# A gated delta-rule layer on one core: two block products of the inverse spread over two array quarters each, and the decay mask made by a skewed DMA instead of a GpSimd addition

## The chip, the core and the metric

The kernel runs on one core of a Trainium2 chip. The core has a matrix engine (TensorE, PE in the profile), a vector engine (DVE), an activation engine (ACT), GpSimd (POOL) and SyncE (SP), which here only issues DMAs; ACT issues the weight loads. The metric is the device time of one execution in microseconds (us), lower is better. Everything is float32.

## What is computed

The reference is one decoder block over 2 sequences of 1024 tokens with 256 channels. Its core is a gated delta rule with 16 key heads, each serving 2 value heads:

```
q, k, v = split(silu(causal_conv4(x @ Wqkv)))        # 16 heads of 128 for q and k, 32 for v
beta = sigmoid(x @ Wb);  g = -exp(A_log) * softplus(x @ Wa + dt_bias)
step:  state = state * exp(g_t)
       delta = (v_t - state' k_t) * beta_t
       state = state + k_t delta'
       out_t = state' q_t
x = layernorm(x + (rmsnorm(out) * silu(x @ Wz)) @ Wout)
x = layernorm(x + (x @ (W * scale)' + bias))
```

The kernel doesn't step token by token. It takes 128 tokens at once (an item). Inside an item the recurrence is the solution of a triangular 128x128 system, one for each of the 4 units (2 sequences times 2 value heads). Its matrix holds products k_i k_j times a decay exp(G_i - G_j), where G is the running sum of g, and times 0 where i is on the wrong side of the diagonal. That factor, decay and mask in one, is the tile `dec`.

## The kernel before

There are 128 items (16 heads times 8 chunks of 128 tokens), and one slot of the loop works on several at once: in slot t the projections, the convolutions and the matrix `mp` of item t+3 are made, item t+2's 16x16 diagonal blocks are inverted, item t+1's are joined to 64x64 blocks, and item t gets its last inverse step, its output and the new state. Three slots ahead of the loop fill this pipeline. The order of the instructions on each engine is written by hand, with a semaphore for each product, and the slot is unrolled four times (`r` is t mod 4).

The parts around the change are these.

**The decay mask.** A prologue writes G of all items and units to DRAM (`g_rows`). In each slot SP loads the rows of one item with all 128 partitions reading the same 2 KB (`log_decays`, L252) into `gr`, a ring of two. GpSimd adds a constant matrix that is -1e30 where it must be masked (L993, `gm`), and ACT takes exp(gm - G_j) into `dec` (L690). DVE multiplies it into `mp` (L895).

**The diagonal blocks.** When `mp` of an item is there, SP writes it to DRAM (`m_rows`, L278), and reads the 32 diagonal 16x16 blocks back, one to a partition (`lanes`, L290). GpSimd inverts them by substitution in 28 small steps (L1008 to L1029) and sets `g_blk`. In the next slot SP writes the inverses out (`from_lanes`, L285, two DMAs), and reads them into their places in `tu` with eight DMAs (L298), the placements. Eight more (L305) put zeros over the diagonal blocks in `mp`. SP issues all of it in program order on one queue.

**The products.** In TensorE's order, each slot ends its inverse in small 64x64 products: L425 and L426 (`p_x`), then for the block off the diagonal X2 (M X1) the product L437 (`p_w`), which ACT copies with a minus sign to `wx` (L638), and L454 (`p_xo`), which ACT copies to `uf` (L650). Projections stand between them. Then `units(11, ...)` (L366, `bank<-dl,uf`) multiplies the inverse with the right side; it waits for `a_xo`, for the placements of item t+1 (`blocks_out`) and for others. It is called the y product below. A 64x64 product occupies one quarter of the 128x128 array: input partitions 0 to 63 or 64 to 127, output partitions 0 to 63 or 64 to 127. `quarters` (L391) uses all four, L425 with L426 three, and L437 and L454 one each:

```
for u in range(U):
    last = nc.tensor.matmul(ps[6][HB:P, HB * u:HB * (u + 1)], mp[0:HB, r3, u, 0, HB:P], uf[0:HB, u, P:P + HB],
                            start=True, stop=True)
```

Of the kernel before, what the change touches and what calls it, by code (L numbers as in the profile page):

```python
# [7 lines left out]
F32 = mybir.dt.float32  # L8
# [37 lines left out]
def build(nc, xwin, xtok, wall, wab, dtb, alog, normw, wout, fw, fscale, fbias, const, out):  # L46
    ctx = ExitStack()
    with ctx:
# [43 lines left out]
        gm = sb("gm", [P, U, P])  # L92
# [23 lines left out]
        g_rows = nc.dram_tensor("g_rows", ((ITEMS + AHEAD + 1) * U, P), F32).ap()  # L116
# [11 lines left out]
        def bank(g, a=None, b=None):  # L128
# [8 lines left out]
        in_acc, lanes_in, lanes_via, blocks_out, blocks_via, outs, rows_via, rows_in, zeroed = (  # L137
            sem(n) for n in "in_acc lanes_in lanes_via blocks_out blocks_via outs rows_via rows_in zeroed".split())
# [13 lines left out]
        g_gm, g_blk, g_nkr, g_nk, g_rstd, g_step = (  # L152
            sem("pool_" + n) for n in "gm blk nkr nk rstd step".split())
# [72 lines left out]
        def _(sp):  # L226
# [17 lines left out]

            sp.wait_ge(pre_d, 14)
            sp.dma_start(g_rows[0:ITEMS * U].rearrange("(c p) i -> p c i", p=P), grows).then_inc(rows_via, 16)
            sp.dma_start(g_rows[ITEMS * U:], grows[0:(AHEAD + 1) * U, 0]).then_inc(rows_via, 16)
            sp.wait_ge(rows_via, 32)

            def log_decays(m, ring):  # L250

                sp.dma_start(gr[:, ring], g_rows[bass.ts(m, U)].rearrange("u i -> (u i)").unsqueeze(0).broadcast_to([P, U * P])).then_inc(rows_in, 16)  # L252

            log_decays(0, 0)
            registers = []
            count_step = (4, 16, 1, 16 * NBLK, 16, 32, 1, 1, 16, 16 * NBLK)

            def count_at(t):
                mb = t + 2
                return (4 * (mb + 1), 16 * mb, mb, 16 * NBLK * (mb - 1), 16 * (mb + 1), 32 * mb, t + 1, t + AHEAD, 16 * (t + AHEAD + 1), 16 * NBLK * mb)  # L260

            def body(t, r, cx, loop):
# [4 lines left out]
                (mt_m, lanes_m, solved_m, placed_m, lanes_via_m, via_m, read_m, masked_m, rows_m, zeroed_m) = registers if steady else counts  # L267
                back = steady or mb > 0

                wait(sp, g_gm, masked_m)  # L270
                sp.wait_ge(rows_in, rows_m)
                log_decays(t + AHEAD + 1, r % 2)
# [27 lines left out]
                if steady or mb >= 0:  # L300

                    wait(sp, zeroed, zeroed_m)
                    for p in range(NBLK):
                        own = slice(BLK * p, BLK * (p + 1))
                        sp.dma_start(mp[own, rb, :, 0, own],  # L305
                                     cst[own, C_ZERO:C_ZERO + U * BLK].rearrange("a (u b) -> a u b", u=U)).then_inc(zeroed, 16)
                if steady:
# [8 lines left out]

# [261 lines left out]
        def _(act):  # L578
# [17 lines left out]
            def body(t, r, cx, loop):  # L596
# [40 lines left out]
                if do3:  # L637
                    copy(wx[low], by_unit(part(6, low, 0, 1)), p_w, a_w, m3, -1.0)  # L638
# [471 lines left out]
```

## Time and profile before

| what | value |
|---|---|
| median of 3 runs | 2399.23 us (2399.05 to 2401.52) |
| the profiled execution, its own time | 2400.91 us |
| its span in the trace | 2399.1 us |
| TensorE's granted clock, mean | 0.993 of full speed |
| busy: PE, DVE, ACT, POOL | 96%, 86%, 75%, 71% of the span |
| DMA queue of SP | 402280 packets, 103.76 MB, 19.5% of 16 engines |

The profiled execution took 1.7 us more than the median, and 1.8 us of it lie outside the span. Busy shares are means over the whole span; they say which engine has little idle time, and not what the other engines make it wait for. Of a head's 8 slots the first has no state to multiply with and the last makes no new one; otherwise they are alike.

### The profile page before, as it was taken

The numbers are of one execution on the slowest core, as the hardware profiler recorded it, in microseconds if no ns is written. First come the engines' busy times: TensorE is split into PE (matmuls) and PEld (weight loads), VectorE is DVE, ScalarE is ACT, GpSimd is POOL, SyncE is SP. The second block draws the span as 40 slices with busy tenths as digits, with TensorE's granted clock in tenths as the row PEclk, the third lists the DMA queues.
The fourth block names the chain that finished last, engine by engine and source line by source line (L and its number), as shares of the span: only waits on it lengthen the run. The fifth ranks groups of instructions, "written<-read, shape, count | busy, mean of one in ns | idle before, by whom it ended". The sixth has DMA issues, their size and how long they took to land.

```text
span 2399.1 us, 79610 instructions
## 1 busy us (share of the span) xinstructions
PE 2310.5 (96%) x23662; PEld 1921.4 (80%) x23662; DVE 2057.0 (86%) x5358; ACT 1792.2 (75%) x6170; POOL 1697.1 (71%) x4565
## 2 busy tenths in 40 slices
PE   5899999999999999999999999999999999999996
PEld 4687888878888787888878888888888888888885
DVE  5688888888888888888888888888888888888888
ACT  3577777777777777777777777777777777777772
POOL 1677777777777777777777777777777777777774
PEclk9899999999999999999999999999999999999998
DMA  3221221222112222122222222221212222222121
GB/s 142 46 58 38 45 56 42 59 42 54 43 42 57 44 54 47 39 53 48 52 48 51 43 45 50 50 51 45 56 37 48 53 45 56 42 54 43 41 59 38
DMA packets 406908, 120.91 MB, mean 50 GB/s; under 512 B 307096, under 2 KB 384744, under 8 KB 406632
## 3 DMA queue, kind: packets, MB, share of 16 engines
q1 hardware_dynamic: 402280, 103.76, 19.5%
q10 hardware_dynamic: 4608, 16.91, 2.2%
q8 instruction: 9, 0.15, 0.0%
q14 instruction: 11, 0.09, 0.0%
HBM read 71.35 MB, written 44.90 MB: 48 GB/s over the span
## 4 chain that ended last, share of the span: by engine, by line
PE 82%; ACT 5%; DMA 3%; DVE 3%; SPq 3%; issue 3%; POOL 1%; DVEq 0%; POOLq 0%; ACTq 0%
PE bank L372 17%; PE bank L366 15%; PE bank L378 9%; PE bank L464 9%; PE bank L536 8%; PE bank L507 4%; ACT ys L612 3%; PE bank L391 3%; PE bank L437 3%; PE bank L454 3%; PE bank L521 3%; PE bank L425 3%; PE bank L492 2%; SPq L298 2%; PE bank L528 2%
## 5 line engine op out<-in xcount | busy, mean ns | idle before, releaser
L1025 POOL TENSOR_TENSOR tl<-tl,prod 32x14 f32<-32x14 f32 (+6 forms) x1820 | 524.5, 288 | 142.6
L1021 POOL TENSOR_TENSOR prod<-lanes,tl 32x14 f32<-32x14 f32 (+6 forms) x1820 | 503.8, 277 | 132.5
L372 PE MATMUL bank<-xw,wh 128*128 (+1 forms) x2096 | 521.9, 391 | 18.6 <-issue 10.2
L372 PEld LDWEIGHTS bank<-xw,wh 128*128 128x128 f32 x2096 | 385.7, 190 | 89.7 <-issue 20.0
L799 DVE SCALAR_TENSOR_TENSOR cv<-bank,wh,cv 128x256 f32<-128x256 f32 x786 | 355.9, 480 | 96.6 <-ACT cv L607 90.0
L799 DVE SCALAR_TENSOR_TENSOR ckq<-bank,wh,ckq 128x256 f32<-128x256 f32 x786 | 344.1, 479 | 20.9 <-ACT ckq L607 5.2
L1008 POOL TENSOR_TENSOR tl<-lanes,cst 32x256 f32<-32x256 f32 x130 | 109.2, 840 | 273.5 <-DMA lanes<-m_rows 273.5
L607 ACT ACTIVATE ckq<-bank,wh 128x256 f32<-128x256 f32 x262 | 124.3, 474 | 236.3 <-PE bank L372 236.3
L464 PE MATMUL bank<-xw,wh 128*128 (+1 forms) x1048 | 260.9, 390 | 0.0
L536 PE MATMUL bank<-wo,og 128*128 128x256 f32 x1032 | 245.8, 381 | 7.9 <-DVE os L852 7.0
L378 PE MATMUL bank<-state,kq 128*128 128x256 f32 x896 | 243.4, 394 | 0.0
L895 DVE SCALAR_TENSOR_TENSOR mp<-bank,bp,dec 128x256 f32<-128x256 f32 x524 | 216.5, 475 | 0.0
L612 ACT ACTIVATE uf<-bank 64x256 f32<-64x256 f32 x512 | 194.1, 379 | 29.3 <-PE bank L426 20.8
L536 PEld LDWEIGHTS bank<-wo,og 128*128 128x128 f32 x1032 | 186.1, 190 | 31.9 <-DVE os L852 10.8
L464 PEld LDWEIGHTS bank<-xw,wh 128*128 128x128 f32 x1048 | 187.0, 188 | 30.7
L607 ACT ACTIVATE cv<-bank,wh 128x256 f32<-128x256 f32 x262 | 124.2, 474 | 99.1 <-PE bank L372 96.8
L993 POOL TENSOR_TENSOR gm<-gr,cst 128x512 f32<-128x512 f32 x131 | 166.6, 1271 | 43.0 <-DMA gr<-g_rows 37.5
L694 ACT ACTIVATE os<-os,rstd 128x128 f32<-128x128 f32 x512 | 163.7, 390 | 37.6 <-POOL rstd L1018 37.6
L858 DVE SCALAR_TENSOR_TENSOR state<-state,si,bank 128x128 f32<-128x128 f32 x448 | 125.7, 342 | 61.8 <-PE bank L366 61.8
L378 PEld LDWEIGHTS bank<-state,kq 128*128 128x128 f32 x896 | 152.2, 190 | 20.5
L690 ACT ACTIVATE dec<-gm,si 128x128 f32<-128x128 f32 x524 | 167.0, 399 | 0.0
L1018 POOL TENSOR_TENSOR rstd<-var,mhalf 128x4 f32<-128x4 f32 x128 | 130.5, 1019 | 38.6 <-DVE var L881 37.3
(137 smaller groups left out, 5493.9 us busy)
## 6 DMA issues: line engine op xcount, KB each, us to landing
gr<-g_rows SPq DMA_DIRECT2D x132, 256.0 KB, 3.2
m_rows<-mp SPq DMA_DIRECT2D x130, 256.0 KB
mp<-cst SPq DMA_DIRECT2D x1040, 4.0 KB, 1.8
tu<-from_lanes SPq DMA_DIRECT2D x1032, 8.0 KB, 1.7
wh<-wall ACTq DMA_DIRECT2D x16, 776.0 KB, 4.4
from_lanes<-tl SPq DMA_DIRECT2D x258, 32.0 KB
lanes<-m_rows SPq DMA_DIRECT2D x130, 32.0 KB, 1.9
wo<-wout ACTq DMA_DIRECT2D x16, 256.0 KB, 2.7
```

Source lines behind the costliest of these rows:

```text
L366: last = nc.tensor.matmul(bank(g, U, P)[:, u], left(u), right(u), start=True, stop=True)
L372: last = nc.tensor.matmul(bank(g, NB, WIN), w[:, n, k, :], xw[:, cx, k, :, :], start=k == 0, stop=k == KT - 1)
L378: last = nc.tensor.matmul(bank(g, NB, 2 * P)[:, b], kq[:, r3, b, n, :], state[:, b].rearrange("p v d -> p (v d)"), start=True, stop=True)
L464: last = nc.tensor.matmul(zb[:, v], w[:, 4 + v, k, :], xw[:, cx, k, :, TAPS - 1:WIN], start=k == 0, stop=k == KT - 1)
L536: last = nc.tensor.matmul(bank(22, NB, HID)[:, b], og[:, NV * b + v], wo[:, v, :], start=v == 0, stop=v == NV - 1)
L607: nc.scalar.activation(dst, bank(g, NB, WIN)[:, :, 0:P], ACT.Copy, scale=taps[:, TAPS * n:TAPS * n + 1]).then_inc(a_tap, 1)
L612: nc.scalar.activation(dst, src, ACT.Copy, scale=scale).then_inc(done, 1)
L690: nc.scalar.activation(dec[:, u], gm[:, u], ACT.Exp, bias=si[:, r1, 0, u:u + 1]).then_inc(a_dec, 1)
L799: nc.vector.scalar_tensor_tensor(dst, bank(g, NB, WIN)[:, :, i:i + P], taps[:, TAPS * n + i:TAPS * n + i + 1], dst, ALU.mult, ALU.add).the ...
L895: nc.vector.scalar_tensor_tensor(mp[:, r1, u], bank(20, 4, P)[:, 2 * (u // NV):2 * (u // NV) + 2], bp[:, u:u + 1], bc(dec[:, u], 1, 2), AL ...
L1021: nc.gpsimd.tensor_tensor(part, bc(lanes[:, j, j + 1:], 2, j), bc(tl[:, 0, j, 0:j], 1, n), ALU.mult).then_inc(g_step, 1)
L1025: nc.gpsimd.tensor_tensor(tl[:, 0, j + 1:, 0:j], tl[:, 0, j + 1:, 0:j], part, ALU.subtract).then_inc(g_step, 1)
```

## The change

**Products.** L437's four products are issued in the order units 0, 2, 1, 3. Units 0 and 1 (the first sequence) still write output partitions 64 to 127, units 2 and 3 write 0 to 63. L454's likewise, with the halves exchanged. Both quarters of a pair read the same 64 input partitions. As the results now lie on both halves of the bank, ACT takes two copies of half the width for each instead of one.

**Mask.** The constant that GpSimd added is gone, and so is `gm`. In DRAM a row of `g_rows` is now 256 wide: G, then 128 times -1e30. `to_square` copies, for each unit and each j, the 129 numbers that begin at place j of that row, one behind the other, into `g_square`, DRAM to DRAM. Read back with a pitch of 128, row j then holds -1e30 for i < j and G_i from i = j on. `log_decays` loads these 128x128 squares (512 runs of 512 bytes), and ACT's exponential reads `gr` itself.

**Order.** `log_decays` moves from the head of a slot to its end, behind the zeros, one slot later than before, and `to_square` for the item after stands behind it.

```
@@ -113,7 +112,8 @@
-        g_rows = nc.dram_tensor("g_rows", ((ITEMS + AHEAD + 1) * U, P), F32).ap()
+        g_rows = nc.dram_tensor("g_rows", ((ITEMS + AHEAD + 2) * U, 2 * P), F32).ap()
+        g_square = nc.dram_tensor("g_square", (2, U, P * (P + 1)), F32).ap()
...
@@ -242,34 +242,46 @@
+            sp.wait_ge(in_c, 16 * 4)
+            sp.dma_start(g_rows[0:ITEMS * U, P:].rearrange("(c p) i -> p c i", p=P),
+                         never.unsqueeze(1).broadcast_to([P, ITEMS * U // P, P])).then_inc(rows_via, 16)
+            sp.dma_start(g_rows[ITEMS * U:, P:], never[0:(AHEAD + 2) * U]).then_inc(rows_via, 16)
             sp.wait_ge(pre_d, 14)
-            sp.dma_start(g_rows[0:ITEMS * U].rearrange("(c p) i -> p c i", p=P), grows).then_inc(rows_via, 16)
-            sp.dma_start(g_rows[ITEMS * U:], grows[0:(AHEAD + 1) * U, 0]).then_inc(rows_via, 16)
-            sp.wait_ge(rows_via, 32)
-
-            def log_decays(m, ring):
-
-                sp.dma_start(gr[:, ring], g_rows[bass.ts(m, U)].rearrange("u i -> (u i)").unsqueeze(0).broadcast_to([P, U * P])).then_inc(rows_in, 16)
-
-            log_decays(0, 0)
+            sp.dma_start(g_rows[0:ITEMS * U, 0:P].rearrange("(c p) i -> p c i", p=P), grows).then_inc(rows_via, 16)
+            sp.dma_start(g_rows[ITEMS * U:, 0:P], grows[0:(AHEAD + 2) * U, 0]).then_inc(rows_via, 16)
+            sp.wait_ge(rows_via, 64)
+
+            def to_square(m, ring):
+
+                rows_m = g_rows[bass.ts(m, U)]
+                sp.dma_start(g_square[ring].rearrange("u (j d) -> u j d", j=P),
+                             bass.AP(rows_m.tensor, rows_m.offset, [[2 * P, U], [1, P], [1, P + 1]])).then_inc(squared, 16)
+
+            def log_decays(ring):
+
+                sp.dma_start(gr[:, ring], g_square[ring][:, 0:P * P].rearrange("u (j i) -> j u i", j=P)).then_inc(rows_in, 16)
+
+            to_square(0, 0)
+            to_square(1, 1)
+            sp.wait_ge(squared, 32)
+            log_decays(0)
             registers = []
-            count_step = (4, 16, 1, 16 * NBLK, 16, 32, 1, 1, 16, 16 * NBLK)
+            count_step = (4, 16, 1, 16 * NBLK, 16, 32, 1, 4, 16, 16 * NBLK, 16)
...
                 mb = t + 2
-                return (4 * (mb + 1), 16 * mb, mb, 16 * NBLK * (mb - 1), 16 * (mb + 1), 32 * mb, t + 1, t + AHEAD, 16 * (t + AHEAD + 1), 16 * NBLK * mb)
+                return (4 * (mb + 1), 16 * mb, mb, 16 * NBLK * (mb - 1), 16 * (mb + 1), 32 * mb, t + 1, 4 * (t + AHEAD), 16 * (t + AHEAD + 1),
+                        16 * NBLK * mb, 16 * (t + AHEAD + 2))
...
                     counts = count_at(t)
-                (mt_m, lanes_m, solved_m, placed_m, lanes_via_m, via_m, read_m, masked_m, rows_m, zeroed_m) = registers if steady else counts
+                (mt_m, lanes_m, solved_m, placed_m, lanes_via_m, via_m, read_m, decayed_m, rows_m, zeroed_m,
+                 squared_m) = registers if steady else counts
                 back = steady or mb > 0
-                wait(sp, g_gm, masked_m)
-                sp.wait_ge(rows_in, rows_m)
-                log_decays(t + AHEAD + 1, r % 2)
                 if steady or mb >= 0:
...
@@ -304,6 +316,11 @@
                                      cst[own, C_ZERO:C_ZERO + U * BLK].rearrange("a (u b) -> a u b", u=U)).then_inc(zeroed, 16)
+                sp.wait_ge(rows_in, rows_m)
+                sp.wait_ge(squared, squared_m)
+                wait(sp, a_dec, decayed_m)
+                log_decays(r % 2)
+                to_square(t + AHEAD + 2, (r + 1) % 2)
                 if steady:
...
@@ -433,9 +451,10 @@
                     pe.wait_ge(a_x1, m3 + 1)
-                    for u in range(U):
-                        last = nc.tensor.matmul(ps[6][HB:P, HB * u:HB * (u + 1)], mp[0:HB, r3, u, 0, HB:P], uf[0:HB, u, P:P + HB],
-                                                start=True, stop=True)
+                    for n in range(NV):
+                        for u, o in ((n, halves[1]), (NV + n, halves[0])):
+                            last = nc.tensor.matmul(ps[6][o, HB * n:HB * (n + 1)], mp[0:HB, r3, u, 0, HB:P], uf[0:HB, u, P:P + HB],
+                                                    start=True, stop=True)
                     last.then_inc(p_w, 1)
...
@@ -450,9 +469,10 @@
                     pe.wait_ge(a_xl, m3 + 1)
-                    for u in range(U):
-                        last = nc.tensor.matmul(ps[6][0:HB, HB * (U + u):HB * (U + u + 1)], wx[HB:P, u], uf[HB:P, u, HB:P],
-                                                start=True, stop=True)
+                    for n in range(NV):
+                        for u, o in ((n, halves[0]), (NV + n, halves[1])):
+                            last = nc.tensor.matmul(ps[6][o, HB * (U + n):HB * (U + n + 1)], wx[HB:P, u], uf[HB:P, u, HB:P],
+                                                    start=True, stop=True)
                     last.then_inc(p_xo, 1)
...
@@ -635,7 +655,10 @@
                 if do3:
-                    copy(wx[low], by_unit(part(6, low, 0, 1)), p_w, a_w, m3, -1.0)
+                    act.wait_ge(p_w, m3 + 1)
+                    for n, h in enumerate((low, top)):
+                        last = nc.scalar.activation(wx[low, NV * n:NV * (n + 1)], by_unit(ps[6][h, 0:NV * HB]), ACT.Copy, scale=-1.0)
+                    last.then_inc(a_w, 1)
                 tap0(2, cv[:, :, 0, :], 9, p_v0, d_v)
...
@@ -647,7 +670,10 @@
                     unless_first(act, loop, r, q_scaled)
-                    copy(uf[top, :, HB:P], by_unit(part(6, top, 1, 2)), p_xo, a_xo, m3)
+                    act.wait_ge(p_xo, m3 + 1)
+                    for n, h in enumerate((top, low)):
+                        last = nc.scalar.activation(uf[top, NV * n:NV * (n + 1), HB:P], by_unit(ps[6][h, HB * U:HB * (U + NV)]), ACT.Copy)
+                    last.then_inc(a_xo, 1)
                 act.wait_ge(d_cvk, m1 + 1)
...
@@ -683,11 +709,11 @@
                                              accum_out=sso[:, u:u + 1]).then_inc(a_sso, 1)
-                act.wait_ge(g_gm, m1 + 1)
+                act.wait_ge(rows_in, 16 * (m1 + 1))
                 act.wait_ge(d_si, m1 + 1)
...
                 for u in range(U):
-                    nc.scalar.activation(dec[:, u], gm[:, u], ACT.Exp, bias=si[:, r1, 0, u:u + 1]).then_inc(a_dec, 1)
+                    nc.scalar.activation(dec[:, u], gr[:, (r + 1) % 2, P * u:P * (u + 1)], ACT.Exp, bias=si[:, r1, 0, u:u + 1]).then_inc(a_dec, 1)
                 if do3:
...
@@ -987,11 +1013,6 @@
-                pool.wait_ge(rows_in, 16 * (m1 + 1))
-                wait(pool, a_dec, 4 * m1)
-                wait(pool, a_on, m3 + 1)
-                nc.gpsimd.tensor_tensor(gm[:], gr[:, (r + 1) % 2].rearrange("p (u i) -> p u i", u=U), bc(never, 1, U),
-                                        ALU.add).then_inc(g_gm, 1)
                 if steady or mb >= 0:
...
@@ -1058,7 +1079,7 @@
-    c[:, C_NEG:C_NEG + P] = np.where(i[:, None] > i[None, :], NEVER, 0.0)
+    c[:, C_NEG:C_NEG + P] = NEVER
```

On SP one slot of the loop (r = 2, and the head of the next) stood in this order before. `m_rows` to `mp<-cst` are the DMAs named above, ISA and REGISTER_ALU are the sequencer's arithmetic.

```order
L252 DMA gr<-g_rows 128x512
L278 DMA m_rows<-mp 128x4x128
L285 DMA from_lanes<-tl 4x8x256 x2
L290 DMA lanes<-m_rows 32x16x16
L298 DMA tu<-from_lanes 16x8x16 x8
L305 DMA mp<-cst 16x4x16 x8
L309 ISA x2
L252 ISA
L252 DMA gr<-g_rows 128x512
```

After the change the same stretch reads:

```order
L290 DMA m_rows<-mp 128x4x128
L297 DMA from_lanes<-tl 4x8x256 x2
L302 DMA lanes<-m_rows 32x16x16
L310 DMA tu<-from_lanes 16x8x16 x8
L317 DMA mp<-cst 16x4x16 x8
L262 DMA gr<-g_square 128x4x128
L257 ISA
L257 DMA g_square<-g_rows 512x1x129
L326 ISA x2
```

The load of `gr` stays where it was in time, between the zeros and the next `m_rows`, now ahead of the counters' arithmetic; the copy into `g_square` is a new DMA between it and the next slot's `m_rows`. The copies of the two products on ACT, in one slot, stood so before:

```order
L612 ACTIVATE uf<-bank 64x4x64 x3
L636 ACTIVATE vt<-bank,nk 128x128 x4
L612 ACTIVATE wx<-bank 64x256
L607 ACTIVATE cv<-bank,wh 128x2x128 x2
L644 ISA
L646 ACTIVATE os<-bank,si 128x128 x4
L612 ACTIVATE uf<-bank 64x4x64
```

and now:

```order
L632 ACTIVATE uf<-bank 64x4x64 x3
L656 ACTIVATE vt<-bank,nk 128x128 x4
L660 ACTIVATE wx<-bank 64x128 x2
L627 ACTIVATE cv<-bank,wh 128x2x128 x2
L667 ISA
L669 ACTIVATE os<-bank,si 128x128 x4
L675 ACTIVATE uf<-bank 64x2x64 x2
```

Each of `wx<-bank` and the last `uf<-bank` became two. TensorE has the same instructions in the same places, and GpSimd goes from `nk` (L988) straight to the first step of the inversion (L1008).

## Rows read from the trace of the kernel before

**Rows 1.** Chain that ended last, one slot: start us, us, what
```profile
1239.68 0.20 PE bank L425 x2
...
1240.29 0.01 PE bank L426
...
1241.80 0.60 PE bank L437 x8
...
1244.37 0.60 PE bank L454 x8
...
1253.56 0.62 PE bank L391 x32
```

**Rows 2.** Timeline of SP, same slot (x: DMAs issued)
```profile
1238.07 0.40 SPq L278 DMA_DIRECT2D m_rows<-mp  x1
...
1241.41 3.64 SPq L298 DMA_DIRECT2D tu<-from_lanes  x8
1245.09 5.14 SPq L305 DMA_DIRECT2D mp<-cst  x8
1250.72 0.37 SPq L252 DMA_DIRECT2D gr<-g_rows  x1
1255.78 0.39 SPq L278 DMA_DIRECT2D m_rows<-mp  x1
1256.26 1.35 SPq L285 DMA_DIRECT2D from_lanes<-tl  x2
```

**Rows 3.** Timelines of PE and DVE, same slot
```profile
1246.74 1.05 PE L366 MATMUL bank<-dl,uf 128*128 128x128 f32 x8
...
1254.09 1.65 DVE L895 SCALAR_TENSOR_TENSOR mp<-bank,bp,dec 128x256 f32<-128x256 f32 x4
```

**Rows 4.** Waits, whole span: us in total, times, longest
```profile
PE bank L366 <- DMA tu<-from_lanes: 8.9, 17, 2.4
```

**Rows 5.** Chain that ended last, a slot that waited for placements
```profile
1227.15 1.71 DMA tu<-from_lanes
...
1228.91 1.17 PE bank L366 x8
```

**Rows 6.** Timelines of ACT and POOL, slot of rows 1
```profile
1245.78 0.38 ACT L612 ACTIVATE uf<-bank 64x256 f32<-64x256 f32 x1
...
1242.50 0.84 POOL L1008 TENSOR_TENSOR tl<-lanes,cst 32x256 f32<-32x256 f32 x1 [2.17 <-DMA lanes<-m_rows]
...
1254.98 0.84 POOL L1029 TENSOR_TENSOR tl<-tl,cst 32x256 f32<-32x256 f32 x1
```

**Rows 7.** Groups of instructions: busy us, mean ns of one, idle before
```profile
L993 POOL TENSOR_TENSOR gm<-gr,cst 128x512 f32<-128x512 f32 x131 | 166.6, 1271 | 43.0 <-DMA gr<-g_rows 37.5
...
L657 ACT ACTIVATE zs<-bank 128x512 f32<-128x512 f32 x131 | 78.3, 597 | 54.5 <-PE bank L464 54.5
...
L671 ACT ACTIVATE nn<-bank 128x256 f32<-128x256 f32 x129 | 48.5, 376 | 3.2 <-PE bank L391 3.2
```

**Rows 8.** Stretches: us, busy, TensorE's clock, DMA share, GB/s
```profile
1253.60:1256.60 3.00, 3.00 (x46) 2.67 (x47) 2.97 (x8) 1.32 (x5) 2.61 (x8) 1.00 0.00 0
1256.70:1257.60 0.90, 0.90 (x16) 0.53 (x17) 0.74 (x3) 0.49 (x2) 0.87 (x2) 1.00 0.94 280
1257.75:1258.55 0.80, 0.80 (x18) 0.68 (x13) 0.80 (x4) 0.61 (x3) 0.31 (x1) 1.00 0.19 52
```

**Rows 9.** DMA in tenths, 40 slices of 1250.72:1255.78, then 1255.78:1258
```profile
DMA  0210000033644655344310000000000000000000
...
DMA  0000000000000000259999999999999987413123
```

**Rows 10.** Start of the span: SP, ACT; then a DMA issue, us to landing
```profile
34.63 7.75 SPq L252 DMA_DIRECT2D gr<-g_rows  x3
...
49.01 1.28 ACT L690 ACTIVATE dec<-gm,si 128x128 f32<-128x128 f32 x4
...
gr<-g_rows SPq DMA_DIRECT2D x132, 256.0 KB, 3.2
```

More of the change, by code:

```diff
@@ L91, in build @@
         gr = sb("gr", [P, 2, U * P])
-        gm = sb("gm", [P, U, P])
         dec = sb("dec", [P, U, P])
@@ L136, in build @@
         in_ab, in_x1, in_x2 = sem("in_ab"), sem("in_x1"), sem("in_x2")
-        in_acc, lanes_in, lanes_via, blocks_out, blocks_via, outs, rows_via, rows_in, zeroed = (
-            sem(n) for n in "in_acc lanes_in lanes_via blocks_out blocks_via outs rows_via rows_in zeroed".split())
+        in_acc, lanes_in, lanes_via, blocks_out, blocks_via, outs, rows_via, rows_in, squared, zeroed = (
+            sem(n) for n in "in_acc lanes_in lanes_via blocks_out blocks_via outs rows_via rows_in squared zeroed".split())
         (p_k, p_q, p_v0, p_v1, p_z, p_ks, p_qs, p_n, p_sq, p_x, p_w, p_xo, p_y, p_py,
@@ L150, in build @@
         d_tap = [sem(f"dve_tap_{n}") for n in ("k", "q", "v0", "v1")]
-        g_gm, g_blk, g_nkr, g_nk, g_rstd, g_step = (
-            sem("pool_" + n) for n in "gm blk nkr nk rstd step".split())
+        g_blk, g_nkr, g_nk, g_rstd, g_step = (
+            sem("pool_" + n) for n in "blk nkr nk rstd step".split())
         pre, pre_a, pre_d, pre_p = sem("pre"), sem("pre_act"), sem("pre_dve"), sem("pre_pe")
@@ L315, in _ @@
             slots(sp, body)
+            sp.wait_ge(squared, 16 * (ITEMS + AHEAD + 2))
             sp.wait_ge(lanes_in, 16 * (ITEMS + AHEAD - 1))
@@ L812, in body @@
                     dve.wait_ge(pre_d, 20)
-                    dve.wait_ge(rows_via, 32)
+                    dve.wait_ge(rows_via, 64)
                 if do3:
```

## The prediction

> **What bounds the kernel now.** The page's shares name TensorE (96% busy), so I read one slot of the chain that ended last. From L425 to the last small product TensorE stands in it almost without a break: L437 and L454 take 0.60 us each of the chain [rows 1]. Before I believe in a cut of them I look for what TensorE waits for where the cut lands, and that is the y product (L366, `dl,uf`), for the placements. The waits show it 17 times in the span, 8.9 us in all [rows 4]: once in each head and once more. In the other 111 slots the placements are in time, and the question is by how much.
>
> SP's timeline gives it [rows 2]. The slot is 17.71 us long (1238.07 to 1255.78). SP starts when DVE has finished `mp` (1254.09 + 1.65 = 1255.74 [rows 3], SP at 1255.78). Its eight placements end at 1241.41 + 3.64 = 1245.05; the last began some 0.44 us before, at 1244.61. In a slot that waited, the last placement landed 1.71 us after its issue began, y began 0.05 us later and took 1.17 us [rows 5]. The same here would be y from 1246.37 to 1247.54. It ran from 1246.74 to 1247.79 [rows 3]. So the loop placements, y, `mp`, SP, placements would need 17.71 - 0.25 = 17.46 us by itself. TensorE's own work is only a quarter of a microsecond above it.
>
> **The products.** One quarter takes its eight passes (four float32 products, two passes each) in 0.60 us. L391 does 32 passes on four quarters in 0.62 us, and in L425/L426, 24 passes on three, the last seven steps from about 1239.88 to 1240.29 are 0.058 us apart [rows 1]. Both groups hold quarters that share their input partitions, as the changed ones do. So a quarter costs 0.058 us a step, and two quarters side by side should save four of eight steps: 0.23 us in L437 and 0.23 in L454, 0.46 us a slot, from 17.71 to 17.25. The bounds are 0 (no overlap) and 0.30 (all of it halves). Both groups stand ahead of y, whose floor is 17.46, so 0.25 us of the 0.46 is worth something and 0.21 turns into a wait for placements. In 17 slots the wait is there already and nothing is gained.
>
> **ACT's extra copies.** A copy of 512 columns takes 597 ns and one of 256 takes 376 [rows 7], so 0.86 ns a column and 266 ns for 128. Two of them are 0.53 us where one was 0.38; the upper bound is two at the full 0.38, 0.76. The second pair (`uf`) is the one that y waits for. It started at 1245.78 [rows 6] and ends by 1246.31 if it starts no earlier, just as the placements land (1246.32). Since the projections ahead of it come up to 0.23 us earlier too, I cost it at nothing; at the upper bound and with no earlier start it ends at 1246.54, and takes 0.2 us of the 0.25 back.
>
> **GpSimd.** The addition goes, 1271 ns a slot [rows 7]. It lies ahead of L1008, which then waited 2.17 us for `lanes` [rows 6]. That wait grows to 3.4 us and nothing starts sooner: worth 0. GpSimd's inversion ends at 1254.98 + 0.84 = 1255.82 and SP's `from_lanes` is issued at 1256.26 [rows 2, 6], so 0.44 us is between them; a slot shorter by 0.25 leaves 0.19, and this loop does not bind.
>
> **SP's queue.** The load of `gr` now needs 512 runs of 512 bytes, as `m_rows` does, and `to_square` is new. On SP they cost two issues of 0.4 to 0.7 us behind the zeros, which end at 1250.23, and SP then idled until 1255.78 but for the 0.37 us of the old load [rows 2]: covered. ACT needs `gr` a slot later, in the middle of the next slot, so a load of 3.2 us [rows 10] isn't waited for. The squares are made one slot earlier still.
>
> What isn't covered by itself is the transfer. The queue is used in order, and the next thing on it is `m_rows`, which starts the bound loop. The old load moved data from about 1.0 us after its issue for 14 slices of 0.127 us; from 1253.6 to 1256.6 nothing moved; `m_rows` moves data from 16 slices of 0.0555 us, 0.9 us, after its issue [rows 8, 9]. After the change the load is issued at about 1250.3 and moves data from 1251.3 to 1252.25 (at `m_rows`' pace, 0.95 us), and the square follows at 1252.25. The next `m_rows` would move at 1255.78 + 0.9 - 0.25 = 1256.4. The square has 4.2 us.
>
> How many engines it gets decides. `from_lanes` also has four as its outermost size, and while it moves, the DMA share is 0.19 [rows 8], as of at most four engines of 16. The square's source has four units outermost, so I take four engines with 128 runs of 516 bytes each: 4.2 us is enough at up to 32.5 ns a run. (The Trainium skill, DMA: Bandwidth & Descriptors, section on why a DMA increments its semaphore by 16, has the rule: the outermost sizes of both sides set how many engines share a transfer. The trace agrees.)
>
> No row shows a copy within DRAM. Lower bound: `m_rows`, 280 GB/s at a share of 0.94 of 16 engines for 0.90 us, is 0.94 x 0.90 x 16 us over 492 runs of 512 bytes, 27.5 ns [rows 8], so 3.5 us for the square. Upper bound: the old `gr` load, whose reads all fall on one 2 KB row, took 1.77 us for 8 packets of 2 KB per engine, 55 ns for each 512 bytes [rows 9], 7.1 us. `m_rows` is nearest, in size and in writing DRAM; I take its price with a little on top, under 32 ns, and cost the square at nothing.
>
> **At the start** two squares come before the first load. SP gets there at 34.6 us; 1.0 + 2 x 3.5 us of moving and 3.2 us of the load end at about 42.6 + 3.2 = 45.8, and ACT's first exponential was at 49.01 [rows 10]: nothing. At 55 ns it would be 4 us late, once.
>
> **The sum.** 111 slots x 0.25 us = 28 us off the profiled execution's 2400.9: 2373. It stood 1.7 us above the median, so 2371 us against 2399.2, 1.2% faster.
>
> **Rival 1: the square runs into the next `m_rows` (slower).** Four engines with long lines delay a quarter of `m_rows`, then `from_lanes` on the same engines, so `lanes` and the placements. Nothing absorbs it: the delay moves zeros, load and square along with it, so each slot loses all of (128 x price - 4.2 us). At 34.4 ns the gain of 0.25 us is used up; each nanosecond more is 0.128 us a slot, 16 us in all. For it speaks the margin of 5 ns; that the 516-byte runs begin at multiples of 4 bytes, where every run of `m_rows` begins on a multiple of 512; and that the one load with much overlap in its reads was the slow one. Against it, the four readers ask for much less than those 16 did. At 39 ns, between the two bounds: 5.0 us, a slot of 17.46 + 0.8, so 0.55 x 128 = 70 us slower, 2470. At 55 ns 2.9 us a slot over 17.46, 2.65 x 128 = 340 us, 2740.
>
> The Trainium skill speaks for this rival: DMA: Bandwidth & Descriptors, section on how a descriptor splits into AXI transactions, has reads start on 256-byte boundaries and the bytes ahead cost time. By its beats a run of 516 bytes would cost about a fifth more on average than an aligned one, as my estimate from the page some 33 to 34 ns and 4.3 us, a gain half used up. No row here has such a run.
>
> **Rival 2: the pairs don't overlap,** because both products read the same partitions. Then TensorE needs what it needed, ACT's 0.15 us lies in its waits, and it stays at 2399. Only the three- and four-quarter groups speak against it, and strongly.
>
> **Rival 3: the placements land sooner than in the slots that waited,** so that all 0.46 us counts: 111 x 0.46 = 51 us, 2349. The placements' landing varies by about 0.1 us either way, so I think a part of it possible and the whole not.
>
> **Chances.** Forecast, with a part of rival 3 and of small collisions in it (its own range 2358 to 2392): 0.52. Rival 1 beyond 34.4 ns: 0.38. Rival 2, or a collision that just uses the gain up: 0.07. The rest 0.03. A measurement of this kernel can tell 0.2%, some 5 us. Faster 0.52, same 0.09, slower 0.39. The range is 2358 to 2485: prices up to 40 ns are in it, those above (about 0.1) are not.
>
> **What the next profile would show.** Right: L437's and L454's successors take about 0.37 us of the chain instead of 0.60; the slot is near 17.45 us; y waits for placements in nearly every slot, some 0.1 to 0.2 us; GpSimd waits 3.4 us for `lanes`; a DMA share near 0.25 for 3.5 to 4.2 us behind the load of `gr`, ended before the next `m_rows`. Wrong: SP's wait for `m_rows` ahead of `lanes` grows by more than 0.3 us and y waits over 0.5 us (rival 1), the two groups still take 0.60 us (rival 2), or `dec` waits for `gr`.

## The result and the profile after

| | median us (runs) | ratio to the kernel before, 95% | span us | granted clock |
|---|---|---|---|---|
| before | 2399.58 (2399.05 to 2401.52, 5 runs) | | 2399.1 | 0.993 |
| changed | 2386.27 (2384.6 to 2388.75, 5 runs) | 0.9944 [0.993, 0.9959] | 2382.7 | 0.992 |

The change is 0.56% faster, where 1.2% was forecast: 13 us came of 28. The sign was right and the result lies in the range, but 15 us of the forecast gain are missing. The spans are those of the profiled executions; that of the changed kernel took 2384.6 us, 1.7 under its median.

The chain that ended last, one slot of the changed kernel (L310, L384, L456, L474 and L484 are now what L298, L366, L437, L454 and L464 were; start, us, what), answers to [rows 1, 5]:

```profile
1237.84 0.43 SPq L310
1238.27 0.04 issue
1238.31 1.63 DMA tu<-from_lanes
1239.94 0.04 issue
1239.99 1.17 PE bank L384 x8
...
1252.88 0.38 PE bank L456 x8
1253.26 1.97 PE bank L390 x8
1255.23 0.38 PE bank L474 x8
1255.61 1.49 PE bank L484 x6
```

Each of the two changed groups takes 0.38 us of the chain instead of 0.60: 0.22 us apiece, where the prediction worked out 0.23. In this slot the chain's y product starts 0.04 us behind a transfer. The slot is not a usual one, though: it is the one behind a load of `wo`, called w below.

Waits of the whole span (us in total, times, longest), against [rows 4, 6]:

```profile
POOL tl L1029 <- DMA lanes<-m_rows: 459.6, 130, 7.4
...
PEld bank L384 <- DMA tu<-from_lanes: 68.4, 128, 4.7
...
PE bank L384 <- DMA tu<-from_lanes: 20.5, 36, 4.3
```

TensorE's weight load for y is now late in every one of the 128 slots, where before it was in 17 (15.8 us), and y itself is late in 36 slots instead of 17. GpSimd waits 3.5 us a slot (459.6 over 130), as foretold. But the name behind the arrow is only that of the last of several semaphores, and the experiments show that it is in part the wrong one.

Groups (busy us, mean ns of one, idle before), against [rows 7]:

```profile
L675 ACT ACTIVATE uf<-bank 64x128 f32<-64x128 f32 x256 | 69.6, 272 | 1.5
...
L660 ACT ACTIVATE wx<-bank 64x128 f32<-64x128 f32 x256 | 69.2, 270 | 4.6
...
L474 PE MATMUL bank<-uf,wx 64*64 64x64 f32 x1024 | 57.4, 231 | 0.0
L456 PE MATMUL bank<-uf,mp 64*64 64x64 f32 x1024 | 57.4, 230 | 0.0
```

ACT's small copy takes 272 ns, estimated at 266. A single pass takes hardly longer when two run side by side (230 ns, 224 before); the busy time of all 1024 passes of a group fell, from 86 us to 57.4.

SP's timeline of one slot, against [rows 2], and the DMA engines' busy share in tenths over 40 slices of 1208.5 to 1216.5, against [rows 9]:

```profile
1208.52 0.52 SPq L262 DMA_DIRECT2D gr<-g_square  x1
1209.27 0.71 SPq L257 DMA_DIRECT2D g_square<-g_rows  x1
1213.63 0.38 SPq L290 DMA_DIRECT2D m_rows<-mp  x1
1214.13 1.30 SPq L297 DMA_DIRECT2D from_lanes<-tl  x2
```

```profile
DMA  1002003648974112222222323333336999932122
```

This reads as the prediction asked: the load of `gr` (the 9 in slice 11, 1210.5), then some 16 slices of 0.2 us at 2 to 3 tenths, the square on four of 16 engines, then the nines of `m_rows` from about 1214.6. In the trace's DMA records its 516-byte packets take 32.6 ns each on the mean, and from the first to the last of a square 4.0 us pass (nine in ten between 3.80 and 4.21). The square isn't over before `m_rows` begins: its last packet ends 1.2 us behind the issue of `m_rows`, whose first packet moves at 0.93, so the two overlap, by 0.26 us on the mean and in 110 of the 113 slots looked at below.

One slot in eight looks different: the one in which ACT issues the 256 KB load of `wo`. First SP, then ACT's queue:

```profile
1226.19 0.52 SPq L262 DMA_DIRECT2D gr<-g_square  x1
1227.13 0.73 SPq L257 DMA_DIRECT2D g_square<-g_rows  x1
1231.39 0.39 SPq L290 DMA_DIRECT2D m_rows<-mp  x1
1231.88 1.29 SPq L297 DMA_DIRECT2D from_lanes<-tl  x2
1234.46 0.33 SPq L302 DMA_DIRECT2D lanes<-m_rows  x1
```

```profile
1229.83 0.35 ACTq L644 DMA_DIRECT2D wo<-wout  x1
```

Both share the engines with the square, and `lanes` is issued 3.07 us behind `m_rows` (1234.46 - 1231.39; `lanes` reads what `m_rows` writes and waits for it). The mean over the 16 such slots is 3.20; before it was 2.33 in every slot.

For the experiments I took the slot's length (from one issue of `m_rows` to the next) out of SP's timeline, for the 113 slots from the seventeenth issue of `m_rows` on, and averaged by the slot's place among the eight of a head (us; w: the slot behind the load of `wo`; h: the head's first slot, in which y waited before):

| | w | 2 | 3 | 4 | 5 | 6 | 7 | h | all | time us |
|---|---|---|---|---|---|---|---|---|---|---|
| before | 17.70 | 17.73 | 17.72 | 17.92 | 17.64 | 17.73 | 17.61 | 17.59 | 17.70 | 2399.6 |
| changed | 17.93 | 17.49 | 17.54 | 17.59 | 17.51 | 17.49 | 17.43 | 17.44 | 17.55 | 2386.3 |
| e1 | 17.53 | 17.49 | 17.52 | 17.63 | 17.50 | 17.53 | 17.42 | 17.64 | 17.53 | 2377.8 |
| e2 | 17.92 | 17.71 | 17.72 | 17.91 | 17.64 | 17.73 | 17.61 | 17.42 | 17.71 | 2405.3 |
| e3 | 17.51 | 17.51 | 17.51 | 17.60 | 17.48 | 17.49 | 17.40 | 17.48 | 17.50 | 2374.1 |
| e5 | 17.50 | 17.49 | 17.48 | 17.61 | 17.46 | 17.50 | 17.40 | 17.14 | 17.45 | 2367.2 |
| e7 | 17.64 | 17.70 | 17.70 | 17.89 | 17.63 | 17.69 | 17.64 | 17.56 | 17.68 | 2397.8 |
| e8 | 18.87 | 17.94 | 17.92 | 17.89 | 18.02 | 17.92 | 17.59 | 18.14 | 18.03 | 2449.5 |
| e11 | 17.45 | 17.30 | 17.27 | 17.37 | 17.26 | 17.26 | 17.17 | 17.13 | 17.28 | 2346.4 |
| e13 | 17.48 | 17.43 | 17.42 | 17.58 | 17.43 | 17.42 | 17.32 | 17.61 | 17.46 | 2370.0 |

The changed kernel is slow in the slot w alone. In the slots 2 to 7 it stands where e1 does, 0.2 us below before and not 0.25.

The same slots show what y starts behind. In the 85 slots of kinds 2 to 7, y of the changed kernel starts within 0.06 us of the last placement's landing in 25; in the other 60 it starts 0.30 to 0.35 us behind the end of ACT's copies of `uf`. In e1 the placements hold y in 46 of the 85. So two things end at nearly the same time, and the later one counts.

### The profile page after: what moved, and what is told of

It is laid out like the page before. It is cut to its first block, busy times and chain, and to the rows that moved or that the text cites. A ratio compares the mean times of both kernels' runs of the same rounds, so it can differ in the third digit from the quotient of the medians.

```text
span 2382.7 us, 79838 instructions
## 1 busy us (share of the span) xinstructions
PE 2279.3 (96%) x23662; PEld 1856.7 (78%) x23662; DVE 2053.4 (86%) x5358; ACT 1829.5 (77%) x6426; POOL 1522.0 (64%) x4434
## 4 chain that ended last, share of the span: by engine, by line
PE 67%; DMA 8%; SPq 7%; DVE 5%; ACT 5%; issue 5%; POOL 3%; DVEq 0%; POOLq 0%; ACTq 0%
PE bank L384 16%; PE bank L390 14%; PE bank L396 7%; PE bank L484 7%; PE bank L556 6%; SPq L310 5%; DMA from_lanes<-tl 4%; ACT ys L632 3%; PE bank L527 3%; DMA tu<-from_lanes 3%; PE bank L512 2%; PE bank L409 2%; PE bank L541 2%; DVE mp L921 2%; PE bank L443 2%
## 5 line engine op out<-in xcount | busy, mean ns | idle before, releaser
L1029 POOL TENSOR_TENSOR tl<-lanes,cst 32x256 f32<-32x256 f32 x130 | 109.1, 839 | 459.6 <-DMA lanes<-m_rows 459.6
L484 PE MATMUL bank<-xw,wh 128*128 (+1 forms) x1048 | 260.9, 390 | 0.0
L484 PEld LDWEIGHTS bank<-xw,wh 128*128 128x128 f32 x1048 | 187.0, 188 | 30.6
L384 PEld LDWEIGHTS bank<-dl,uf 128*128 128x128 f32 x1024 | 124.7, 192 | 68.4 <-DMA tu<-from_lanes 68.4
L384 PE MATMUL bank<-dl,uf 128*128 128x128 f32 x1024 | 147.2, 287 | 21.1 <-DMA tu<-from_lanes 20.5
L716 ACT ACTIVATE dec<-gr,si 128x128 f32<-128x128 f32 x524 | 167.0, 399 | 0.0
L632 ACT ACTIVATE uf<-bank 64x256 f32<-64x256 f32 x384 | 145.4, 379 | 27.4 <-PE bank L444 21.1
```

What stands on the lines that cost most here:

```text
L384: last = nc.tensor.matmul(bank(g, U, P)[:, u], left(u), right(u), start=True, stop=True)
L484: last = nc.tensor.matmul(zb[:, v], w[:, 4 + v, k, :], xw[:, cx, k, :, TAPS - 1:WIN], start=k == 0, stop=k == KT - 1)
L632: nc.scalar.activation(dst, src, ACT.Copy, scale=scale).then_inc(done, 1)
L716: nc.scalar.activation(dec[:, u], gr[:, (r + 1) % 2, P * u:P * (u + 1)], ACT.Exp, bias=si[:, r1, 0, u:u + 1]).then_inc(a_dec, 1)
```

## The experiments

All times are medians, with the ratio to the kernel before in the same session and its interval. The cuts of code leave out the semaphore increments and mark other gaps with dots.

| kernel | us | ratio |
|---|---|---|
| e1 products alone | 2377.84 | 0.9903 [0.9888, 0.9918] |
| e2 mask alone | 2405.27 | 1.0023 [1.0014, 1.0032] |
| e3 changed, square on 16 engines | 2374.07 | 0.9895 [0.988, 0.991] |
| e4 changed, `wo` load of 2 KB | 2377.57 | 0.9907 [0.9892, 0.9922] |
| e5 e3 + one `from_lanes` transfer | 2367.15 | 0.9863 [0.9848, 0.9878] |
| e6 before + one `from_lanes` transfer | 2392.25 | 0.9967 [0.9955, 0.9979] |
| e7 second group and its copies alone | 2397.81 | 0.9992 [0.9983, 1.0001] |
| e8 changed + 64 runs more | 2449.53 | 1.0208 [1.0192, 1.0223] |
| e9 e5 + wait on the copy last | 2349.86 | 0.9795 [0.9782, 0.9808] |
| e10 e7 + wait on the copy last | 2380.98 | 0.9924 [0.991, 0.9938] |
| e11 e5 + copies of `uf` early | 2346.41 | 0.9779 [0.9766, 0.9792] |
| e12 e9 and e11 together | 2345.86 | 0.9776 [0.9763, 0.979] |
| e13 e1 + copies of `uf` early | 2369.98 | 0.9876 [0.9861, 0.9891] |
| e14 e3 + copies of `uf` early | 2369.23 | 0.9873 [0.9858, 0.9888] |
| e15 before + copy of `uf` early | 2399.7 | 1.0001 [0.9992, 1.001] |

**e1 and e2: one part each.** e1 is the kernel before with the two products and their copies changed; e2 is the changed kernel with these taken back.

> The kernel before with the two products on two quarters each and ACT's split copies; mask by the addition, as before. Theory 1 (placements bound the slot at 17.46 us, the square's collisions took the rest): about 2371 us, 28 us under before, y waiting in nearly every slot. Theory 2 (the forecast of the products was itself too high, for ACT's copies or the landing): about 2386 us like the whole change.

> The whole change without its products part: the square, the load of it, no addition. Theory 1: TensorE sets the slots at 17.7 us, so most collisions are covered and only the slot behind the output weights' load loses some 0.2 us and the filling of the pipeline 3 us: 2402 to 2406 us. Theory 2 (the mask part costs nothing by itself): 2399 us.

The products alone save 22 us, the mask alone costs 5 to 6. So both parts miss: the products by 6 us of 28, and the mask, costed at nothing, costs 8.4 beside them (2386.3 against 2377.8). By the slots of e2 the mask loses 0.22 us in w and gains 0.17 in h, and the rest is lost while the pipeline fills, ahead of the fourth `m_rows` (108.11 us, before 104.64).

**e3: the square with its columns outermost.** The same copy, cut over all engines.

```diff
-sp.dma_start(g_square[ring].rearrange("u (j d) -> u j d", j=P),
-             bass.AP(..., [[2 * P, U], [1, P], [1, P + 1]]))
+sp.dma_start(g_square[ring].rearrange("u (j d) -> j u d", j=P),
+             bass.AP(..., [[1, P], [2 * P, U], [1, P + 1]]))
```

> The changed kernel with the square's copy written with j outermost (128) instead of the unit (4). Same runs of 516 bytes. Theory 1: 16 engines instead of four, the copy takes about 1 us instead of 3.9, the collisions go, about 2372 to 2376 us. Theory 2 (what is lost comes from DRAM traffic or from SP's added issues, not from four engines' long lines): 2386 us.

12 us come back. By the spans it is 2382.7 - 2371.7 = 11.0 us, of which the 126 slots that follow the pipeline's start hold 6.6 (2212.7 against 2206.1), and the start nearly all of the rest: the fourth `m_rows` was issued at 107.28 us in the changed kernel, at 102.92 here and at 104.64 before. That number varies among kernels of one kind: 102.36 to 105.29 in the six whose square is on 16 engines, 102.92 to 105.11 in the seven without a square, 107.28 to 108.21 in the three with this square on four. So the square on four engines costs some 3 to 4 us there, and of this pair's 4.4 a part is chance. In the slots all of it is the slot w, 17.93 against 17.51, 16 times 0.42. The copy itself now moves for 2.3 us instead of 4.0, and ends 0.6 us ahead of the next issue of `m_rows` instead of 1.2 behind it. SP's waits ahead of `lanes`, the changed kernel, then e3:

```profile
SPq L302 <- DMA m_rows<-mp: 107.7, 129, 3.1
SPq L310 <- DMA from_lanes<-tl: 46.3, 128, 1.1
```

```profile
SPq L310 <- DMA from_lanes<-tl: 73.9, 127, 1.0
SPq L302 <- DMA m_rows<-mp: 65.5, 129, 1.9
```

With the four-engine square `m_rows` is late in the other slots too, by some 0.15 us, but there SP waits less for `from_lanes` in the next step, and the first placement is issued 3.30 us behind `m_rows` in the changed kernel, 3.33 here. That is why these slots cost nothing.

**e4: a small load of `wo`.** It loads 2 KB of 256 and leaves the rest of `wo` as it was, so the output projection is another.

```diff
-act.dma_start(wo[:], wout[loop[0]])
+act.dma_start(wo[:, 0, 0:4], wout[loop[0]][:, 0, 0:4])
```

> The changed kernel, with the load of a head's output weights cut from 256 KB to 2 KB (the first head's weights then serve nearly all heads, so the output is another). Theory 1: the first slot behind it in each head loses its 0.45 us, 16 x 0.45 = 7 us, so about 2379 us. Rival (the delay of that slot comes from the head's change itself, which has no state in the slot before): 2386 us.

8.7 us come back and the slot w falls to 17.46. So it is the meeting of square, `wo` and `m_rows` that costs, in one slot of eight: the load of `wo` without a square costs nothing either (e1, 17.53).

**e5 and e6: the placements sooner.** The two `from_lanes` transfers are one; e6 does it in the kernel before.

```diff
-for h in range(2):
-    sp.dma_start(from_lanes[:, h].rearrange("p u a b -> u p (a b)"), tl[:, h]...)
+sp.dma_start(from_lanes.rearrange("h u p a b -> (u p) h (a b)"), tl[:]...)
```

> The changed kernel with j outermost in the square, and the two from_lanes DMAs made one (another layout in DRAM), so that the placements can begin some 0.5 us sooner after mp. Nothing else differs. Theory 1 (placements bound the slot at 17.46 to 17.5 us, TensorE's own 17.25 is next): about 17.25 to 17.3 us a slot, 2374 - 113 x 0.22 = 2349 to 2354 us. Rival (another loop, through ACT's copies or DVE, holds the slot at 17.5 us): 2374 us.

> The same one from_lanes DMA in the kernel before, nothing else. Theory 1: TensorE sets 7 of 8 slots there, so only the 17 waits of 8.9 us in all can go: 2392 to 2397 us. If placements bound more than that: well below 2390 us.

The placements' last issue ends 6.54 us behind `m_rows` instead of 6.95, and only the slot h gained (17.14; 17.13 in e6). All others stayed within 0.03 us of e3. This speaks against my theory as it stood: if the placements were the bound, 0.4 us sooner had to show in each slot. Something else held y at the same place. The timelines of ACT and TensorE in e5:

```profile
1246.33 1.14 ACT L668 ACTIVATE os<-bank,si 128x128 f32<-128x128 f32 x4
1247.33 0.55 ACT L674 ACTIVATE uf<-bank 64x128 f32<-64x128 f32 x2
```

```profile
1246.23 1.99 PE L483 MATMUL bank<-xw,wh 128*128 x8
1248.19 1.13 PE L383 MATMUL bank<-dl,uf 128*128 128x128 f32 x8
```

The copies of `uf` end at 1247.88, and y starts 0.31 us later. A transfer ahead of y gave 0.04 (above). Theory 3 came from this: in the steady slots y waits for ACT's copies of `uf`, and pays about 0.3 us behind their end, because the wait on them stands ahead of further waits and register work in TensorE's program, while that on the placements is on y's own first weight load (the trace has it there). In all 85 slots of kinds 2 to 7 of e5 y starts 0.30 to 0.35 us behind the copies, and the placements landed 0.46 us ahead of it on the mean.

**e7: the second group alone.** L454's products and the copy of `uf` as changed, the first group and `wx` as before.

> The kernel before with only the second product (L454, and the copy into uf) on two quarters; the first and its copy as before. Theory 1: it cuts 0.23 us from TensorE, just what the placements leave, so nearly all of the gain of both products: 2378 to 2381 us. Rival (the gain is proportional to TensorE's cut): half of 22 us, 2389 us.

By the prediction's floor 0.23 us a slot should count. It is 2 us in all, which can't be told from nothing (the interval reaches 1.0001), and 0.02 us a slot. The forecast for this run, 2378 to 2381, missed, and its rival too. Nothing ahead of ACT's copies is earlier here, so they start where they did and end 0.55 us on instead of 0.38: at 1246.33 by [rows 6], and with 0.3 behind them y can't start before 1246.63, where it stood at 1246.74 [rows 3]. Even that 0.11 us is lost: y starts 0.05 us sooner on the mean, and then takes 1.13 us instead of 1.05, as it does in other slots in which it had to wait (1.16 in h).

**e8: a longer square.** 64 more runs of 516 bytes ahead of it on the same four engines, 16 on each, so 16 x 32.6 ns = 0.52 us.

```diff
+sp.dma_start(g_spare.rearrange("u (j d) -> u j d", j=16),
+             bass.AP(g_rows.tensor, g_rows.offset, [[2 * P, U], [1, 16], [1, P + 1]]))
 to_square(t + AHEAD + 2, (r + 1) % 2)
```

> The changed kernel with one more DMA ahead of the square's, 64 runs of 516 bytes on the same four engines, 16 for each, into a spare place: 0.5 us more of the four engines' time. Theory 1 (the square ends just as the next m_rows begins, and what goes beyond is lost in every slot): about 0.4 to 0.5 us x 128, 2440 to 2450 us. Rival (the square's time is hidden but for the slot behind the weights' load): 2386 + 16 x 0.5, 2394 us.

63 us slower than the changed kernel, and the mean slot 18.03 against 17.55. The square's last packet ends 7.0 us behind the issue of `gr` instead of 6.4, and 0.48 us a slot are lost, unevenly: 0.94 in w, 0.70 in h, 0.37 in the others. The room was used up. Whether the moving of the 64 runs makes the square late or its own issue, which SP now reaches 0.73 us later, this run doesn't separate.

**e9 and e10: the wait on the copies last.** The same events are waited for; only their order ahead of y is another. e9 is e5 with it, e10 is e7.

```diff
 pe.wait_ge(d_dl, 4 * (m3 + 1))
-pe.wait_ge(a_xo, m3 + 1)
 pe.wait_ge(a_vt, U * m1)
 ...
 pe.wait_ge(d_og, m3 + 1)
+pe.wait_ge(a_xo, m3 + 1)
 units(11, p_y, lambda u: uf[:, u, 0:P], lambda u: dl[:, u])
```

> The kernel of e5 (2367), with one wait of TensorE moved: ahead of y the waits stood a_vt, a_xo, d_dl, d_og and others, and the wait on a_xo (ACT's copies of uf) is now the last of them. It waits for the same events. Theory 3 (in the steady slots y waits for ACT's second copy of uf, and the waits and register arithmetic queued behind that wait on TensorE cost about 0.28 us after the copy's end): y starts about 0.2 us sooner in each of some 110 slots, until the placements (which end 0.4 us sooner in e5) or something else end last: 2345 to 2355. Theory 1 (the placements bound the slot) or a bound elsewhere in the loop (DVE's mask, the square): 2364 to 2370, no change.

> The kernel of e7 (only the second group of products on two quarters, 2398), with the same wait moved last ahead of y. Theory 3: there the copies of uf ended late enough to take back the whole saving; with the wait last y starts about 0.2 us sooner until the placements hold it, at most 0.2 x 110 = 22 us: 2376 to 2384. Theory 1: the placements held y already, 2395 to 2400.

17 us each, from a line that moved. The wait on the copies is now on the instruction right ahead of y's first weight load. One slot of e9, ACT then TensorE:

```profile
1255.52 0.56 ACT L674 ACTIVATE uf<-bank 64x128 f32<-64x128 f32 x2
```

```profile
1254.41 2.00 PE L483 MATMUL bank<-xw,wh 128*128 x8
1256.25 1.10 PE L383 MATMUL bank<-dl,uf 128*128 128x128 f32 x8
```

y starts 0.17 us behind the copies, and 1.84 us behind the projections' first product (L483; e5: 1.96). In the kernel before that was 1.83 (L464 at 1244.91, y at 1246.74): at this distance TensorE has no gap.

**e11 and e12: the copies early.** ACT does its two copies of `uf` ahead of the four scalings that stood before them; TensorE's waits as in e5 (e11) or as in e9 (e12).

```diff
+act.wait_ge(p_xo, m3 + 1)
+for n, h in enumerate((top, low)):
+    last = nc.scalar.activation(uf[top, NV * n:NV * (n + 1), HB:P], ...)
+last.then_inc(a_xo, 1)
 unless_first(act, loop, r, q_scaled)
-act.wait_ge(p_xo, m3 + 1)
-...
```

> The kernel of e5 (2367), with ACT's two copies of uf ahead of its four scalings of ys instead of behind them, and TensorE's waits as in e5. Theory 3: the copies end 0.5 us or more sooner if the scalings stood ahead of them in the slot, and y starts sooner by what the copies held it, some 0.2 us in 110 slots: 2345 to 2355; if ACT was idle before the copies the order changes nothing and TensorE pays the same time behind the wait: 2364 to 2370. Theory 1: 2364 to 2370.

> e9 and e11 together. Theory 3: the better of the two and hardly more, 2343 to 2355, since both take away the same 0.2 us. Theory 1: 2364 to 2370.

Another way to the same 20 us, and the two together give no more that could be told (2345.9 against 2346.4), as one cause must. With the placements 0.4 us and the copies 1.0 us sooner (they end 0.68 us behind the projections' start instead of 1.65) the mean slot is 17.28, 0.43 below before: nearly the whole 0.46 us that the products save. Waits of TensorE for y, e5 first, then e11:

```profile
PEld bank L383 <- DMA tu<-from_lanes: 30.0, 62, 3.3
PEld bank L383 <- ACT ys L631: 25.3, 127, 0.2
PEld bank L383 <- issue: 23.3, 66, 0.4
```

```profile
PEld bank L383 <- ACT ys L631: 25.3, 127, 0.2
PEld bank L383 <- DMA tu<-from_lanes: 19.8, 32, 3.1
```

The 66 idle stretches that e5 had as "issue" (nothing that the profile shows) are gone, and 30 of those put down to the placements with them. They were the copies: in e5 no placement landed within 0.06 us ahead of y in the slots 2 to 7.

**e13 to e15: is there a bound of the placements behind the copies?**

> The kernel of e1 (the products alone, 2378), with ACT's two copies of uf ahead of the four scalings of ys. Theory 3 with the forecast's bound behind it: in e1 y stood 1.41 us behind the last placement's issue, which is also where it stands in slots that wait for the placements, so with the copies early the placements hold y and only some 0.05 to 0.1 us a slot come back, 2368 to 2373, the forecast's own 2371 for the products. Rival: the placements hold nothing and only the copies did, then the whole 0.46 us a slot counts as in e11, and it comes out at 2352 to 2358. If the early copies do nothing without the merged transfer: 2375 to 2380.

> The kernel of e3 (both parts of the change, the square over all DMA engines, 2374), with ACT's two copies of uf ahead of the scalings. Placements hold y: 2365 to 2370. They do not: 2347 to 2355. No effect: 2372 to 2376.

> The kernel before, with ACT's copy of uf ahead of the four scalings, nothing else. Theory 3: in the kernel before TensorE ran without a gap up to y (1.83 us from the eight projection products to y, as in e11) and the copy was in time, so the same time, 2397 to 2401. If the early copies save time for a reason of their own (the scalings, DVE's output), it comes out 10 us or more lower, and e9 to e12 prove less.

There is. With the copies out of the way, but the placements where they were, the slot stops at 17.46 (e14: 17.45), not at 17.28. e14 and e11 differ by the one `from_lanes` transfer alone, and 23 us lie between them; in e5, behind the late copies, the same edit gave 7. In the kernel before the early copy is worth nothing, since TensorE was busy until y there. ACT and TensorE in one slot of e13:

```profile
1247.94 0.56 ACT L656 ACTIVATE uf<-bank 64x128 f32<-64x128 f32 x2
1248.53 1.14 ACT L651 ACTIVATE os<-bank,si 128x128 f32<-128x128 f32 x4
```

```profile
1247.83 2.00 PE L466 MATMUL bank<-xw,wh 128*128 x8
1249.80 1.16 PE L366 MATMUL bank<-dl,uf 128*128 128x128 f32 x8
```

The copies are ready 1.3 us ahead of y, and y still starts 1.97 us behind the projections, 0.14 later than TensorE could. In 66 of the 85 slots of kinds 2 to 7 it starts within 0.06 us of the last placement's landing.

## Why the prediction was half right

- **Products, 0.23 us each: right.** The chain has 0.38 for 0.60 in both, 0.22. The pairs that share input partitions overlap as the groups of three and four quarters did; rival 2 is out.
- **0.25 of the 0.46 counts, 28 us: right, under a condition that the changed kernel doesn't meet.** e13 is this term by itself: a mean of 17.44 in the slots other than h, for a floor of 17.46 in the prediction, and 2370 us where it said 2371. e11 shows the other half: once the placements come 0.4 us sooner, the remaining 0.18 us a slot counts as well. Rival 3 was right only with such an edit, not by itself.
- **ACT's copies, "I cost it at nothing": the first step that failed, 8 us** (2377.8 of e1 less 2370.0 of e13; 5 us beside the square on 16 engines, e3 less e14). The two copies take 0.55 us, as estimated. What was missing is the 0.3 us from their end to y. The step set "ends by 1246.31" beside the placements' landing at 1246.32, as if y could start as soon behind either. [Rows 5] show 0.05 behind a transfer; no row of before showed y behind a copy, because TensorE was busy then, and this interval needed a bound from both sides and had none. With it: 1246.31 + 0.31, less the 0.23 by which the work ahead comes sooner, is 1246.39, just past the placements' 1246.37. That is only 0.02 us, and the slots show 0.07 (e1 17.53, e13 17.46). The rest is that neither end is a fixed time. The last placement lands between 1.64 and 1.84 us behind its issue in eight slots of ten of e1, the copies end 0.05 us later than by this sum, and y starts behind whichever is later: 8.40 us behind `m_rows` on the mean in e1, 8.31 in e13.
- **The square, "cost the square at nothing": the second step that failed, 12 us** (e3), though its parts were right. Four engines, 32.6 ns a run (I took under 32, and 32.5 as the limit), and in seven slots of eight it costs nothing. That last is in part luck: the room was 3.7 us and not 4.2, since the square's first packet moves 2.45 us behind the issue of `gr` and not 1.95, so it runs 0.3 us into `m_rows`, and SP's wait for `from_lanes` happens to cover that (e3). (The Trainium skill, DMA: Bandwidth & Descriptors, section on how a descriptor splits into AXI transactions: my estimate of 33 to 34 ns from its beats was nearer than the row of aligned runs, 27.5. The rule of the same page that the outermost sizes set the number of engines, in the section on why a DMA increments its semaphore by 16, is borne out by e3 too, where the same copy moves for 2.3 us instead of 4.0.)

  The failure is that I measured the room for it in one slot, which had no other transfer in it. ACT's load of 256 KB meets the square in one slot of eight, 6.6 us in all. Another 4.4 us of this pair of profiles are lost while the pipeline fills, some 3 to 4 of them to the square (e3 above). The two squares ahead of the first load cost nothing, as written (ACT's first exponential at 49.03, before 49.01), but those of the slots that fill the pipeline do: `lanes` is issued 3.4, 6.3 and 5.0 us behind the first three `m_rows`, in e3 2.3, 5.0 and 3.3. The prediction had looked at `dec` alone. This is rival 1, in 16 slots and the start instead of everywhere; e8 shows that it comes in every slot once the square ends 0.6 us later, at two thirds of that in the slots 2 to 7 and at more than all of it in w and h.
- **GpSimd 0, ACT's wait for `gr` none: right.** Taking 1.27 us a slot from GpSimd only made it wait 3.5 us.
- **The sum.** 2371 forecast; 2370 with the products and early copies (e13); + 8 for the copies (e1); - 4 for the mask with its square over 16 engines (e3; the head's first slots gain from it, 17.48 against 17.64; why they do was not looked into); + 12 for the square over four: 2386. These steps are differences of runs and depend on their order: with the copies early, the mask is worth 1 us and not 4 (e14 against e13).

What stays open: what of the 0.3 us behind the copy is the wait's own and what the register work behind it; e9 shows only that the order is worth 17 us. The start of the span, 1.7 us shorter in e3 than before (the fourth `m_rows` at 102.92 against 104.64), is no effect of the square: kernels of one kind differ by more there.

The version to keep is e11: both parts, the square over all engines, one `from_lanes` transfer and the copies of `uf` ahead of the scalings. It is 2.2% faster than the kernel before, four times what the change itself gave, and takes one moved block, one order of dimensions and one layout more.

## What to carry to other kernels

When a stall is worked out to go, list everything that the freed instruction waits for, and give each its own time from event to start: here two waits whose events fell within 0.05 us of each other differed by 0.3 us in when they let go, and the order of the waits decided it. When a transfer is put into a gap of a queue, look at the gap in every kind of slot, also the one in which another engine loads its weights. A wait's releaser in a profile is the last semaphore and not always the cause; a run that makes the named transfer sooner, and gains nothing, tells it in one try.

## What the runs showed of the hardware

- **From an event to TensorE's start.** 0.04 to 0.05 us behind a transfer whose semaphore is on the product's own weight load ([rows 5], e13); 0.30 to 0.35 us behind a copy of ACT whose wait stands ahead of four others (e5); at most 0.17 with the wait moved last (e9).
- **A DRAM to DRAM copy of runs of 516 bytes that begin at multiples of 4** takes 32.6 ns a run and engine on four engines (36.5 on 16, e3), against 27.5 for aligned runs of 512 [rows 8], and the order of its dimensions decides between four engines and 16: 12 us of this kernel.
- **Two array quarters with the same input partitions** run side by side: four products of two passes each take 0.38 us instead of 0.60, while one pass's own time stays at 0.23.
- **The same eight passes of y** take 1.05 us where nothing ahead of them waits (before, e11), 1.10 in e9, and 1.13 to 1.16 where they had to wait (e5, and h in every kernel).
